# A shorter feed-forward written around PSUM, and a last token group split in two, in a state-space + mixture-of-experts + feed-forward decoder layer

## The chip, the cores and the metric

The kernel runs on one core of one Trainium2 chip. The metric is device time in microseconds (us) of one execution. The time of the kernel before is the median of three executions. The engines are named as in the profile: PE (matmul, with PEld for its weight loads), DVE (vector), ACT (scalar/activation), POOL (GpSimd) and SP (here only a DMA queue). They run side by side and meet through semaphores.

## What is computed

```python
# x (32, 64, 128), ctx_512 (32, 64, 64) gate weights, itok (32, 64, 64) expert ids 0..7
def _L0_xattn_ref(x, weights, ensembles, proj_in, proj_out):      # 8 experts, 128 -> 256 -> 128
    h = jax.nn.relu(jnp.einsum('edi,bsi->bsed', proj_in, x))
    o = jnp.einsum('eid,bsed->bsei', proj_out, h)
    gate = jnp.einsum('bks,bkse->bse', weights, jax.nn.one_hot(ensembles, E))
    return jnp.einsum('bsei,bse->bsi', o, gate)
def _L0_ffn_ref(x, W1, b1, quantum_phases, quantum_weights_real, quantum_weights_imag, W2, b2):
    hidden = x @ W1 + b1                                          # 128 -> 512
    imag = w_imag * jnp.sin(theta + hidden * 0.1)
    quantum_phase = jnp.cos(theta) * w_real + jnp.sin(theta) * w_imag
    return jax.nn.relu(hidden + quantum_phase * imag * 0.1) @ W2 + b2
x = _layernorm(x + _L0_attn_ref(x, ...))       # diagonal state-space convolution, gelu
x = _layernorm(x + _L0_xattn_ref(x, ...))
x = _layernorm(x + _L0_ffn_ref(x, ...))
```

## The kernel before, in words

The 2048 tokens are four groups `g` of 512 tokens. Features lie on the 128 partitions, so a 512-token tile fills one PSUM bank (128x512 fp32).

**Precision.** A product is made of three fp32r matmuls, `three` (lines 1003 to 1011): high weights times high data, low weights times high data, high weights times low data. "High" is the value rounded to fp32r, "low" what is left. Every operand so needs a high and a low tile.

**Expert stage.** For each group there are 16 blocks (8 experts x 2 halves of 128 hidden features), 64 blocks in all; `n` is the block. PE makes `first_product(n)` into one of three banks `h_ps`; DVE `gate_block(n)` (L844) does relu and the gate into `gated`; ACT `high(n)` (L560) rounds it into `hb_h`; POOL `low(n)` (L435) subtracts it into `hb_l`; PE `second_product(n)` adds three matmuls to the bank `o_ps`. `gated`, `hb_h` and `hb_l` are rings of five; `second_product` runs four blocks behind `first_product` (`LAG`).

**Order.** Each engine walks over slots `t`. In slot `t` it does block `t`, and then whatever other stage is due there: `SLOTS` gives the slot of a stage relative to the group, `LATE` overrides it. So the order on every engine is written out by hand. A wait of one instruction holds all behind it on its engine.

**Around the blocks.** In the first slots DVE makes gate masks and PE sums them; SP stores and reloads gates; groups 1 to 3 get their state-space stage (DVE `multiply` L758, PE `inverse` L985, ACT `gelu`, layer norm, `xt_turn`, `xt_high`, `xt_low`). After a group's experts: `o_evac` (ACT), `o_turn` (four PE transposes), `z2`, `stats2`, `var2`, `norm2` (DVE, with a power on POOL, `rstd2`), `x2_turn` (PE), `x2_high` (ACT), `x2_low` (DVE). All turned tiles share one bank `t_ps`; `before_read` makes each turn wait until the one before has been read.

**Feed-forward.** Four blocks of 128 hidden features per group, `m` = 0 to 15. `f_first` (three matmuls), `f_turn` (ACT L568, PSUM to `turn`, scaled to turns), a rounding (ACT L577 or DVE L853), `f_hid` (ACT L582, the same product from PSUM to SBUF with its bias), `f_frac` (DVE L854), `f_sine` (ACT L587), `f_mix` (DVE L861), `f_high` (ACT L594, for m = 11 to 13 POOL L459), `f_low` (DVE L871), `f_second` (three matmuls, added into `y_ps`). Then `y_evac` (ACT L632), `out_turn`, `z3`, `stats3`, `var3`, `rstd3`, `norm3`, and a store. The last group's feed-forward starts at slot 74 and its `norm3` is in slot 96. `keep_clock` (L946) issues matmuls whose result nobody reads, in the places named by `REST_SLOT` and `REST_LOW`.

Of the kernel before, what the change touches and what calls it, by code (L numbers as in the profile page):

```python
# [33 lines left out]
SLOTS = {  # L34

    "mul_ue": -13, "mul_uo": -11, "mul_ve": -9, "mul_vo": -8, "inverse": -7, "gelu": -7,
    "z1": -6, "stats1": -6, "var1": -5, "rstd1": -5, "norm1a": -4, "norm1b": -3,
    "xt_turn": -2, "xt_high": -2, "xt_low": -1,

    "o_evac": 19, "o_turn": 20, "z2": 21, "stats2": 21, "var2": 21, "rstd2": 21, "norm2": 23, "x2_turn": 25,  # L40
    "x2_high": 23, "x2_low": 26,

    "f_first": 27, "f_turn": 29, "f_hid": 30, "f_frac": 30, "f_sine": 31, "f_mix": 33, "f_high": 34,
    "f_low": 35, "f_second": 37,

    "y_evac": 51, "out_turn": 54, "z3": 53, "stats3": 56, "var3": 57, "rstd3": 59, "norm3": 60,
}
# [4 lines left out]
LATE = {
    1: {"y_evac": 65, "out_turn": 67, "z3": 66, "stats3": 67, "var3": 71, "rstd3": 70, "norm3": 71},
    2: {"mul_ue": 17, "mul_uo": 18, "mul_ve": 19, "mul_vo": 20, "inverse": 21, "gelu": 21, "z1": 22,
        "stats1": 22, "var1": 23, "rstd1": 23, "norm1a": 24, "norm1b": 25, "xt_turn": 27, "xt_high": 27, "xt_low": 29,
        "y_evac": 79, "out_turn": 82, "z3": 85, "stats3": 89, "var3": 90, "rstd3": 92, "norm3": 91},
    3: {"mul_ue": 21, "mul_uo": 22, "mul_ve": 23, "mul_vo": 24, "inverse": 26, "gelu": 25, "z1": 27,
        "stats1": 35, "var1": 36, "rstd1": 37, "norm1a": 38, "norm1b": 39, "xt_turn": 43, "xt_high": 43, "xt_low": 45,
        "o_turn": 68, "z2": 68, "stats2": 68, "var2": 69, "rstd2": 69, "norm2": 70, "x2_turn": 73,
        "x2_high": 71, "x2_low": 72, "f_first": 74, "f_turn": 76, "f_hid": 77, "f_frac": 77, "f_sine": 78,  # L60
        "f_mix": 79, "f_high": 83, "f_low": 81, "f_second": 83, "y_evac": 91, "out_turn": 88, "z3": 91,
        "stats3": 93, "var3": 94, "rstd3": 95, "norm3": 96},
# [1134 lines left out]
```

## Time and profile before

| | |
|---|---|
| time, median of 3 (lowest to highest) | 213.53 us (212.05 to 214.72) |
| the profiled execution: time, span | 213.42 us, 211.5 us |
| busy in the span | PE 174.8 us (83%), DVE 176.2 us (83%), POOL 144.9 us (69%), ACT 125.6 us (59%) |
| mean granted TensorE clock | 0.961 |
| first gate block, block 28, block 48 | start at 37.5, 102.6, 140.1 us |
| last matmul of the expert stage | starts at 178.0 us |
| bytes from and to HBM | 11.09 MB read, 1.10 MB written |

The span runs from the first to the last instruction, final store included; 1.9 us of the execution lie outside it. A busy share counts the whole span: the part up to 37.5 us is preparation, then blocks run until 178.2 us, and 33.3 us are left for what follows the last block. Matmuls overlap each other, so their busy time is not the number of columns they stream; the distance between two starts is.

### The profile page before, as it was taken

Reading aid. Unit: us, or ns where it says so; the run is one execution under the profiler, and the core shown is the slowest. Engines: PE = TensorE matmul, PEld = TensorE weight load, DVE = VectorE, ACT = ScalarE, POOL = GpSimd, SP = SyncE. Lnnn points to the kernel's source line nnn. Section 1 sums busy time; section 2 is a strip of 40 time slices with the busy share of each in tenths; the row PEclk is TensorE's granted clock in tenths of the full one; section 3 lists DMA queues with packets and bytes.
Section 4 is the critical chain, followed back from the end, with each engine's and each line's share of the span. In section 5 each row is a group of like instructions: output and inputs, shape, how many; then the busy total and the mean of one; then the engine's idle time right before and its main releaser. Section 6 shows DMA issues by size and latency. Waiting matters only on the chain.

```text
span 211.5 us, 2573 instructions
## 1 busy us (share of the span) xinstructions
PE 174.8 (83%) x716; PEld 116.4 (55%) x716; DVE 176.2 (83%) x379; ACT 125.6 (59%) x225; POOL 144.9 (69%) x141
## 2 busy tenths in 40 slices
PE   0786998899999894976999969999975998789650
PEld 0333535356374563652887858888854765456330
DVE  7899777498699899794568999998999787978991
ACT  5579322454426543234599479789546878649733
POOL 7799546987547999764869986989755981162422
PEclk9999559999999999999999999999999699999997
DMA  4990000028045005999800000000000010001002
GB/s 99 405 398 5 2 0 2 0 81 122 0 80 122 6 1 105 134 178 198 152 33 0 0 0 3 2 2 0 0 0 5 0 50 0 0 2 50 2 0 99
DMA packets 5502, 12.34 MB, mean 58 GB/s; under 512 B 472, under 2 KB 600, under 8 KB 5232
## 3 DMA queue, kind: packets, MB, share of 16 engines
q1 hardware_dynamic: 5488, 12.18, 23.8%
q8 instruction: 5, 0.08, 0.1%
q14 instruction: 9, 0.07, 0.1%
HBM read 11.09 MB, written 1.10 MB: 58 GB/s over the span
## 4 chain that ended last, share of the span: by engine, by line
DVE 21%; PE 20%; POOL 10%; issue 10%; ACT 3%; POOLq 0%; ACTq 0%; DVEq 0%
POOL hb_l L435 7%; PE bank L1011 6%; PE bank L1006 6%; PE bank L1007 5%; DVE scr L844 4%; DVE stat L763 3%; POOL rs L425 3%; DVE tbuf L854 2%; DVE tbuf L758 1%; DVE tbuf L861 1%; DVE act_l L871 1%; DVE scr L915 1%; DVE uv L758 1%; DVE scr L782 1%; DVE ppow L782 1%
## 5 line engine op out<-in xcount | busy, mean ns | idle before, releaser
L435 POOL TENSOR_TENSOR hb_l<-scr,hb_h 128x512 fp32r<-128x512 f32 x64 | 92.6, 1460 | 24.3 <-ACT hb_h L560 24.1
L560 ACT ACTIVATE hb_h<-scr 128x512 fp32r<-128x512 f32 x64 | 39.9, 629 | 41.5 <-DVE scr L844 41.3
L844 DVE SCALAR_TENSOR_TENSOR scr<-bank,gbuf 128x512 f32<-128x512 f32 x64 | 43.5, 684 | 18.5 <-PE bank L1011 15.8
L425 POOL TENSOR_TENSOR rs<-ve,nhalf 128x4 f32<-128x4 f32 x11 | 13.2, 1200 | 23.4 <-DVE ve L777 23.4
L1006 PE MATMUL bank<-xt_h,win_h 128*128 128x512 f32 x64 | 27.1, 423 | 0.5 <-ACT xt_h L553 0.5
L1011 PE MATMUL bank<-xt_l,win_h 128*128 128x512 f32 x64 | 25.7, 401 | 0.8 <-DVE xt_l L794 0.8
L1006 PE MATMUL bank<-hb_h,wout_h 128*128 128x512 f32 x64 | 25.6, 400 | 0.1
L1007 PE MATMUL bank<-xt_h,win_l 128*128 128x512 f32 x64 | 25.3, 396 | 0.0
L1011 PE MATMUL bank<-hb_l,wout_h 128*128 128x512 f32 x64 | 25.3, 395 | 0.0
L1007 PE MATMUL bank<-hb_h,wout_l 128*128 128x512 f32 x64 | 25.2, 394 | 0.0
L1006 PEld LDWEIGHTS bank<-xt_h,win_h 128*128 128x128 f32 x64 | 12.1, 190 | 11.1 <-issue 4.1
L854 DVE SCALAR_TENSOR_TENSOR tbuf<-scr,tbuf 128x512 f32<-128x512 f32 x16 | 15.6, 976 | 2.0 <-ACT scr L577 1.6
L738 DVE SCALAR_TENSOR_TENSOR gbuf<-gbuf 128x512 f32<-128x512 int32 x16 | 15.5, 974 | 0.3 <-issue 0.3
L861 DVE SCALAR_TENSOR_TENSOR tbuf<-tbuf,cff 128x512 f32<-128x512 f32 x16 | 14.6, 915 | 0.2 <-ACT tbuf L587 0.2
L871 DVE SCALAR_TENSOR_TENSOR act_l<-tbuf,act_h 128x512 fp32r<-128x512 f32 x16 | 13.4, 836 | 1.5 <-POOL act_h L459 1.4
L1011 PEld LDWEIGHTS bank<-xt_l,win_h 128*128 128x128 f32 x64 | 12.2, 190 | 4.0 <-DVE xt_l L794 1.2
L1006 PEld LDWEIGHTS bank<-hb_h,wout_h 128*128 128x128 f32 x64 | 12.3, 192 | 3.6 <-ACT scr L601 1.0
L946 PE MATMUL bank<-win_h 128*128 128x512 f32 x46 | 12.7, 414 | 1.6 <-ACT uv L493 1.6
L1007 PEld LDWEIGHTS bank<-hb_h,wout_l 128*128 128x128 f32 x64 | 12.3, 192 | 2.7
L1011 PEld LDWEIGHTS bank<-hb_l,wout_h 128*128 128x128 f32 x64 | 12.2, 190 | 2.7
L1007 PEld LDWEIGHTS bank<-xt_h,win_l 128*128 128x128 f32 x64 | 12.2, 191 | 1.9
L935 PE MATMUL bank<-xs,scr 64*128 64x512 f32 x32 | 10.7, 752 | 1.2 <-ACT tbuf L493 1.2
(188 smaller groups left out, 346.8 us busy)
## 6 DMA issues: line engine op xcount, KB each, us to landing
gbuf<-gates SPq DMA_DIRECT2D x6, 1024.0 KB, 12.4
xs<-in_x_dram SPq DMA_DIRECT2D x2, 512.0 KB, 5.0
gbuf<-in_w_in_dram SPq DMA_DIRECT2D x1, 1024.0 KB, 7.4
gbuf<-in_w_out_dram SPq DMA_DIRECT2D x1, 1024.0 KB, 10.5
...
```

What stands on the lines that cost most here:

```text
L425: tt(rs[o][:, :], ve[o][:, :], nhalf[:, :], ALU.pow).then_inc(s_power[k], 1)
L435: tt(hb_l[:, n % RING, :], gated[n % RING], hb_h[:, n % RING, :].bitcast(F32), ALU.subtract) \
L560: av(hb_h[:, n % RING, :], gated[n % RING], ACT.Copy).then_inc(S["hi"], 1)
L738: stt(mask[n % MR], ids[:, GT * a:GT * (a + 1)], float(e), gws[:, GT * a:GT * (a + 1)], ALU.is_equal, ALU.mult).then_inc(S["mask"], 1)
L844: stt(gated[n % RING], h_ps[n % HR], 0.0, gate_g[g % NGB][:, e * GT:(e + 1) * GT], ALU.max, ALU.mult).then_inc(S["gated"], 1)
L854: stt(turn[m % FB], whole[m % 2], ROUND, turn[m % FB], ALU.subtract, ALU.subtract) \
L861: stt(hid[f], turn[f], cff[:, f:f + 1], hid[f], ALU.mult, ALU.add).then_inc(S["mix"], 1)
L871: stt(act_l[:, m % AR, :], hid[m % FB], 0.0, act_h[:, m % AR, :].bitcast(F32), ALU.max, ALU.subtract).then_inc(S["al"], 1)
L946: mm(dst, win_h[:, 0:P], win_h[:, 0:GT], start=True, stop=True)
L1006: mm(dst, wh, vh, start=first, stop=False)
L1007: mm(dst, wl, vh, start=False, stop=False)
L1011: return mm(dst, wh, vl, start=False, stop=last)
```

## The change

It has two parts.

**Feed-forward.** The first product stays in its PSUM bank until the mix. `f_whole` replaces `f_turn` and the rounding: one ACT instruction from PSUM into an int32 tile. `f_frac` reads the PSUM bank again and subtracts that integer. The sine takes its phase as a bias. `f_mix` adds the product straight from PSUM; `f_hid` is gone. `f_relu` puts relu and bias into an fp32 tile. `f_high`, `f_low` and the split of W2 into high and low are gone: `f_second` is one fp32 matmul with the fp32 weights `w2_sb`.

**Last group in two parts.** Group 3's experts and all that comes after them run in two parts of 256 tokens (`PARTS`): 48 blocks of 512 and 32 of 256 tokens, 80 slots; 20 feed-forward blocks, the last eight 256 wide. The last part's turned tiles lie in `h_ps[2]`, its output sum in `o_ps`. `x2_h` and `x2_l` have two buffers. The output is stored in five pieces instead of four. The order is given in quarter slots (`AT`, `Q = 4`), and of the `keep_clock` matmuls in and after the expert stage three stay (`REST`, unit 345) instead of 28.

```diff
-SLOTS = { ... }
-F_STEP = (4, 4, 2, 1)
-LATE = { ... }
+Q = 4
+AT = {
...
+    "inverse": (37, 89, 104),
+    "xt_turn": (57, 114, 177),
+    "o_evac": (74, 135, 197, 262, 328),
+    "o_turn": (83, 151, 214, 273, 339),
+    "z2": (84, 148, 218, 272, 334),
+    "norm2": (93, 157, 243, 289, 353),
+    "x2_turn": (102, 169, 255, 307, 360),
+    "x2_high": (93, 161, 259, 300, 356),
+    "x2_low": (99, 168, 264, 311, 362),
+    "f_first": (109, 127, 141, 163, 178, 192, 220, 240, 277, 286, 301, 313, 330, 340, 348, 349, 365, 372, 376, 377),
+    "f_whole": (110, 122, 142, 157, 174, 189, 223, 253, 279, 290, 303, 311, 332, 343, 351, 355, 369, 370, 376, 381),
+    "f_frac": (115, 131, 144, 159, 179, 200, 236, 256, 285, 298, 312, 321, 339, 348, 356, 364, 373, 377, 381, 384),
+    "f_sine": (115, 134, 146, 165, 181, 196, 229, 265, 288, 297, 312, 326, 339, 348, 361, 364, 376, 378, 382, 384),
+    "f_mix": (126, 135, 154, 170, 188, 211, 239, 276, 295, 303, 319, 327, 344, 349, 362, 365, 378, 382, 388, 390),
+    "f_relu": (124, 140, 150, 172, 188, 216, 232, 278, 298, 310, 322, 334, 345, 353, 364, 373, 381, 383, 387, 389),
+    "f_second": (134, 150, 166, 182, 204, 238, 272, 300, 309, 321, 333, 345, 357, 366, 375, 384, 384, 388, 392, 396),
+    "y_evac": (177, 297, 344, 382, 392),
+    "out_turn": (188, 314, 346, 386, 430),
+    "norm3": (224, 351, 371, 436, 438),
...
 }
+    PARTS = ((0, 0, TG), (1, 0, TG), (2, 0, TG), (3, 0, TH), (3, TH, TG))
+    MOE = PARTS
+        F_BANK = (1, 2) * (FW // 2) + (1, 2, 1, 2, 4, 1, 2, 4)
-        REST_SLOT = {70: 3, 72: 5, 78: 10, 87: 4}
-        REST_LOW = {9: 4, 12: 2}
+        REST = {345: 3}
...
-                av(turn[f], f_ps(m), ACT.Identity, bias=tbias[:, f:f + 1], scale=0.1 * INV_TWO_PI)
-                av(whole[m % 2], turn[f], ACT.Copy, bias=ROUND).then_inc(S["whole"], 1)
-                av(hid[f], f_ps(m), ACT.Identity, bias=fc[:, 3 * FB + f:3 * FB + f + 1]).then_inc(S["fev"], 1)
+                av(piece(whole, m), f_ps(m), ACT.Identity, bias=tbias[:, f:f + 1], scale=0.1 * INV_TWO_PI) \
+                    .then_inc(S["whole"], 1)
-                av(turn[m % FB], turn[m % FB], ACT.Sin, scale=-TWO_PI_BELOW).then_inc(S["sine"], 1)
+                av(f_cols(turn, m), f_cols(turn, m), ACT.Sin, bias=sbias[:, f:f + 1], scale=TWO_PI_SAFE) \
+                    .then_inc(S["sine"], 1)
-                av(act_h[:, m % AR, :], hid[m % FB], ACT.Relu).then_inc(S["ah"], 1)
+                av(piece(act_f, m), f_cols(turn, m), ACT.Relu, bias=fc[:, 3 * FB + f:3 * FB + f + 1]) \
+                    .then_inc(S["relu"], 1)
...
-                stt(turn[m % FB], whole[m % 2], ROUND, turn[m % FB], ALU.subtract, ALU.subtract) \
+                stt(f_cols(turn, m), f_ps(m), 0.1 * INV_TWO_PI, piece(whole, m), ALU.mult, ALU.subtract) \
                     .then_inc(S["frac"], 1)
-                stt(hid[f], turn[f], cff[:, f:f + 1], hid[f], ALU.mult, ALU.add).then_inc(S["mix"], 1)
+                stt(f_cols(turn, m), f_cols(turn, m), cff[:, f:f + 1], f_ps(m), ALU.mult, ALU.add) \
+                    .then_inc(S["mix"], 1)
-                stt(act_l[:, m % AR, :], hid[m % FB], 0.0, act_h[:, m % AR, :].bitcast(F32),
-                    ALU.max, ALU.subtract).then_inc(S["al"], 1)
...
-                    pe.wait_ge(S["fev"], m - 1)
+                if F_BANK[m] in F_BANK[:m]:
+                    pe.wait_ge(S["mix"], max(k for k in range(m) if F_BANK[k] == F_BANK[m]) + 1)
...
-                three(y_ps, w2_h[:, w], w2_l[:, w], act_h[:, r, :], act_l[:, r, :], f == 0, f == FB - 1,
-                      (S["al"], m + 1), REST_LOW.get(m, 0)) \
-                    .then_inc(S["fout"], 1)
+                mm(y_cut(p), w2_sb[:, w], piece(act_f, m), start=f == 0, stop=f == FB - 1).then_inc(S["fout"], 1)
```

## Rows read from the trace of the kernel before

**Rows 1.** Stages: us, busy (instructions) of five engines, granted clock, DMA share, GB/s.
```profile
72.30:102.60 30.30, 24.60 (x112) 15.90 (x111) 23.88 (x48) 12.14 (x22) 23.30 (x18) 1.00 0.69 118
102.60:140.10 37.50, 35.60 (x162) 28.85 (x162) 33.32 (x60) 29.64 (x52) 31.11 (x24) 1.00 0.09 19
140.10:178.20 38.10, 34.07 (x146) 26.74 (x145) 33.77 (x61) 26.84 (x49) 27.25 (x20) 0.96 0.02 8
178.20:211.50 33.30, 20.66 (x85) 12.91 (x84) 26.14 (x75) 19.84 (x37) 10.20 (x10) 0.96 0.06 24
```
**Rows 2.** Waits of the whole span: who waited for whom, us in total, times, longest.
```profile
DVE scr L844 <- PE bank L1011: 15.8, 16, 2.9
...
PE bank L985 <- DVE scr L890: 2.6, 1, 2.6
```
**Rows 3.** Groups by form, DVE: out<-in, shapes, count | busy us, mean ns | idle before.
```profile
L844 DVE SCALAR_TENSOR_TENSOR scr<-bank,gbuf 128x512 f32<-128x512 f32 x64 | 43.5, 684 | 18.5 <-PE bank L1011 15.8 <-issue 1.9 <-ACT hb_h L560 0.7
...
L854 DVE SCALAR_TENSOR_TENSOR tbuf<-scr,tbuf 128x512 f32<-128x512 f32 x16 | 15.6, 976 | 2.0 <-ACT scr L577 1.6
...
L861 DVE SCALAR_TENSOR_TENSOR tbuf<-tbuf,cff 128x512 f32<-128x512 f32 x16 | 14.6, 915 | 0.2 <-ACT tbuf L587 0.2
L871 DVE SCALAR_TENSOR_TENSOR act_l<-tbuf,act_h 128x512 fp32r<-128x512 f32 x16 | 13.4, 836 | 1.5 <-POOL act_h L459 1.4
...
L821 DVE TENSOR_TENSOR xt_l<-bank,xt_h 128x256 fp32r<-128x256 f32 x2 | 0.8, 419 | 1.0 <-ACT xt_h L553 1.0
```
**Rows 4.** Groups by form, ACT.
```profile
L560 ACT ACTIVATE hb_h<-scr 128x512 fp32r<-128x512 f32 x64 | 39.9, 629 | 41.5 <-DVE scr L844 41.3
...
L568 ACT ACTIVATE tbuf<-bank,tbias 128x512 f32<-128x512 f32 x16 | 10.8, 673 | 0.0
...
L594 ACT ACTIVATE act_h<-tbuf 128x512 fp32r<-128x512 f32 x13 | 8.1, 622 | 2.8 <-DVE tbuf L861 2.8
...
L553 ACT ACTIVATE xt_h<-bank 128x256 fp32r<-128x256 f32 x2 | 0.7, 380 | 2.6 <-PE bank L1015 2.6
```
**Rows 5.** Groups by form, POOL.
```profile
L435 POOL TENSOR_TENSOR hb_l<-scr,hb_h 128x512 fp32r<-128x512 f32 x64 | 92.6, 1460 | 24.3 <-ACT hb_h L560 24.1
...
L414 POOL TENSOR_TENSOR w_l<-scr,w_h 128x512 fp32r<-128x512 f32 x2 | 3.5, 1736 | 0.0
...
L392 POOL TENSOR_TENSOR scr<-ppow,scr 128x256 f32<-128x256 f32 x1 | 0.7, 725 | 0.1
```
**Rows 6.** Order of time, PE: start us, us; L966 is one fp32 product, then fp32r ones.
```profile
42.00 1.12 PE L966 MATMUL bank<-gbuf,scr 64*128 64x512 f32 x2 [0.98 <-DVE gbuf L738]
43.05 0.50 PE L1006 MATMUL bank<-xt_h,win_h 128*128 128x512 f32 x1
43.38 0.40 PE L1007 MATMUL bank<-xt_h,win_l 128*128 128x512 f32 x1
43.62 0.40 PE L1011 MATMUL bank<-xt_l,win_h 128*128 128x512 f32 x1
```
**Rows 7.** Order of time, PE: four transposes of 128 columns, then a product.
```profile
126.33 0.63 PE L1015 MATMUL bank<-ident,scr 128*128 128x128 f32 x4 [1.77 <-DVE scr L782]
126.71 0.47 PE L1006 MATMUL bank<-act_h,w_h 128*128 128x512 f32 x1
```
**Rows 8.** Order of time, PE, after its longest wait between 104 and 178 us.
```profile
163.70 0.50 PE L1011 MATMUL bank<-x_l,w_h 128*128 128x512 f32 x1 [2.20 <-DVE x_l L904]
...
165.01 0.63 PE L1006 MATMUL bank<-hb_h,wout_h 128*128 128x512 f32 x1
165.43 0.63 PE L1007 MATMUL bank<-hb_h,wout_l 128*128 128x512 f32 x1
```
**Rows 9.** Order of time: last expert matmul, last y_evac, the final store's issue.
```profile
178.01 0.39 PE L1011 MATMUL bank<-hb_l,wout_h 128*128 128x512 f32 x1
...
202.51 0.69 ACT L632 ACTIVATE scr<-bank,fc 128x512 f32<-128x512 f32 x1 [1.32 <-PE bank L1011]
...
208.61 0.33 SPq L326 DMA_DIRECT2D out_dram<-scr  x1
```

More of the change, by code:

```diff
@@ L21 @@
 TWO_PI_BELOW = 6.283185
+TWO_PI_SAFE = 6.283183
 EPS = 1e-5
@@ L27, in view @@
     return bass.AP(ap.tensor, ap.offset + shift, [list(ap.ap[0])] + [list(d) for d in dims])
[L34 to L47, printed above, removed]
@@ L48 @@
-MULS = ("mul_ue", "mul_uo", "mul_ve", "mul_vo")
-PER_BLOCK = {"f_first", "f_turn", "f_hid", "f_frac", "f_sine", "f_mix", "f_high", "f_low", "f_second"}
-F_STEP = (4, 4, 2, 1)
[L52 to L62, printed above, removed]
@@ L212, in s4d_moe_ffn_decoder @@
             "oev ot z2 stats2 var2 rstd2 xn2 x2t x2h x2l "
-            "fin turn whole fev frac sine mix ah ahp al fout "
+            "fin whole frac sine mix relu fout "
             "yev yt z3 stats3 var3 rstd3 res resd")
@@ L259, in s4d_moe_ffn_decoder, with own, tiles_in, due @@
-        LAST_SLOT = slot("norm3", G - 1)
-        TB = 11
-        TE = 14
-        ROUND_DVE = (8, 9, 10, 12, 13, 14, 15)
+        def own(k, p):
+            return k + (PARTS[p][0] % 2 if k == 2 else 0)
+        def tiles_in(k, p):
+            return range(TG) if k == 0 else tiles_of(p)
+        FIRST = {stage: G - len(at) for stage, at in AT.items() if len(at) < G and stage not in ("consts", "w1_low")}
+        FIRST.update({"mask": MR, "spread": 3, "spread_copy": 3})
+        def due(stage, u):
+            return [i + FIRST.get(stage, 0) for i, at in enumerate(AT[stage]) if at == u]
@@ L596, in _ @@
[L596 to L608 removed]
+                    act.wait_ge(S["fout"], piece_free(AR, m) + 1)
@@ L908, in _ @@
+                for p in due("x2_low", u):
+                    dve.wait_ge(S["x2h"], p + 1)
+                    if p >= 2:
+                        dve.wait_ge(S["fin"], FB * (PARTS[p][0] - 1))
+                    g = PARTS[p][0]
+                    tt(cut(x2_l[g % 2], p), cut(turn_ps(p), p), cut(x2_h[g % 2], p).bitcast(F32), ALU.subtract) \
+                        .then_inc(S["x2l"], 1)
+                for m in due("f_mix", u):
                     f_mix(m)
-                if (m := due("f_frac", t)) is not None:
+                for m in due("f_frac", u):
@@ L1134, in _ @@
+                for p in due("out_turn", u):
+                    before_read("out_turn", p)
+                    pe.wait_ge(S["yev"], p + 1)
+                    turn4(turn_ps(p), y_sb, "yt", tiles_of(p))
+                for m in due("f_first", u):
                     f_first(m)
-                if (m := due("f_second", t)) is not None:
+                for m in due("f_second", u):
                     f_second(m)
```

444 lines of the change are left out of this document (226 added, 218 removed).

## The prediction, made before the changed kernel was run

> **What bounds the kernel now.** I read the stage table first, because the page's shares (PE 83%, DVE 83%) average over stages with different limits. From block 28 to the end of the experts, 102.6 to 178.2 us, PE and DVE are both busy nine tenths of the time and the DMA share is below 0.1 [rows 1]. Overlapping matmuls make PE's busy time ambiguous, so I counted columns. Two 512-column fp32r matmuls start 0.24 us apart in one row [rows 6]; over a run of them the step is 0.228. A product of three takes 0.684 us, an expert block (two products) 1.37. In 102.6 to 140.1 PE has 20 blocks, five `f_first`, three `f_second` and three sets of transposes (0.38 to the next start [rows 7], taken as 0.44): 27.4 + 3.4 + 2.1 + 1.3 = 34.2 us of 37.5. In 140.1 to 178.2 it has 36 expert products (16 first, 20 second, for `LAG`), six `f_first`, five `f_second`, three sets: 24.6 + 4.1 + 3.4 + 1.3 = 33.4 of 38.1. So this stretch is bound by PE with 8.0 us of gaps, of which the 2.2 us wait for `x_l`, and about 2 us lost to the slow clock behind it, are the largest [rows 8]. The wait table agrees: DVE's gate op waits for PE 15.8 us in all [rows 2].
>
> From 72.3 to 102.6 it is another matter: 2.5 us per block, PE busy 24.6 of 30.3 us [rows 1], because DVE's multiplies and norms come late and PE stands in its queue behind them, 2.6 us once in front of an `inverse` [rows 2].
>
> From 178.2 on there is a chain for one group of 512 tokens; DVE is busiest, 26.1 of 33.3 us [rows 1]. It runs through out-projection, norm, four feed-forward blocks to the last `y_evac` at 202.5, norm, and the store issued at 208.6, 2.9 us before the end [rows 9].
>
> **Feed-forward, DVE, ACT, POOL.** `f_frac` and `f_mix` take 0.98 and 0.92 us; the gate op, which has one operand in PSUM, takes 0.68 [rows 3]. I give the new ones 0.68, or 0.42 at 256 columns (the row of that width [rows 3]). `f_low` (0.84) goes. A full block so costs DVE 1.37 us instead of 2.73 and sometimes a rounding; ACT 0.67 + 0.62 + 0.62 (whole, relu and, by the same width, sine) instead of those with one more 0.67 and often a second pass [rows 4]. The W2 low pass, 1.74 us of POOL, goes from the crowded slot 15 [rows 5]. Cost while PE is the bound: nothing is gained directly; it shrinks the gaps. In the tail it is on the path.
>
> **Feed-forward, PE.** The second product becomes one fp32 matmul. L966 is an fp32 product of 512 columns and 128-column weights: it starts at 42.00, the next matmul at 43.05, and that one needs 0.33 instead of 0.23 until its successor starts [rows 6]. So its price in the stream is 1.05 + 0.10 = 1.16 us against 0.684: **+0.47 us** a block, against the change. Half-width: the streaming part (0.85) halves, the exposed loads stay, about 0.73 against 0.36. Its bounds: nothing exposed, 0.85; everything exposed, 1.16. I take 1.16, since the row is the same type and shape of weights.
>
> The Trainium skill (page "FP8 and Floating Point Precision", section TensorE Precision Notes) counts true FP32 as four passes; and its page "TensorE: Matmul & The Clock Gate" (Part 2, what each phase is for) says that the queue pulls weight loads ahead of matmuls in flight. By these two alone a product would cost four passes and hide its loads, some 3 us less over ten blocks; the row shows the loads in the open.
>
> **Half-width blocks.** 32 blocks of 256 columns replace 16 of 512. PE: 0.12 us a matmul if columns bound it; 128-column transposes with a weight load each start 0.09 to 0.11 apart [rows 7], so the load just fits under 256 columns. Bounds: 0.107 (columns only) and 0.19 (the load's own duration if not overlapped, which the transposes speak against). I take 0.12: 0.72 us a block, 23.0 for all against 21.9. DVE 0.42, ACT 0.38 [rows 3, 4], POOL 0.73 [rows 5] per block, all within 0.72 to 0.75. POOL is as near to the limit as PE.
>
> **PE up to the last expert product.** Slots 28 to 47 now: 20 blocks 27.4, four `f_first` 2.7, four `f_second` 4.6, five sets of transposes 2.2 = 36.9. From slot 48: 32 half `first_product` 11.5, four full and 32 half `second_product` 14.2, seven `f_first` and one half 5.2, six `f_second` 7.0, transposes 1.8 = 39.7. Together 76.6 against 67.6. Gaps: DVE's load in this stretch falls from 67.1 us [rows 1] to about 58 (nine blocks less 0.84 + 0.5 each, plus 2.5 for narrow gate ops), so I cut the 8.0 us of gaps to 5. They don't vanish: `f_first` now waits for the mix two blocks back, since the bank is held until then (before: until `f_hid`), and behind it in PE's queue wait the expert products; and with 256 columns the three `h_ps` banks cover half the time. Bounds 2 and 10.
>
> Before slot 28: `inverse` of group 2 moves from slot 21 behind slot 22, so that PE does a block while DVE makes `z2`, and POOL loses its 1.74. I take 2.0 us off, bounds 0 and 4. T0, the end of the experts: 102.6 - 2.0 + 76.6 + 5 = **182.2 us**, 4 us later than before.
>
> **The tail.** I walked the queues from T0 in the order of `AT`. Behind the last expert product PE does m10's `f_second` (1.1), then the transposes of the last part; z2, statistics and power bring `var2` to 3.7 and the power to 4.7. But DVE has z3 of group 2 (unit 348) ahead of `norm2` (353), and z3 waits for m11's `f_second`, `y_evac`, `out_turn`: `norm2` ends at 6.8, `x2_turn` at 7.6, and `x2_low`, behind group 2's statistics and one fraction, at 9.3. `f_first` of m16 follows; ACT then has whole, sine, relu of four narrow blocks (0.35 to 0.38 each) and 1.65 us of group 2's `norm3` between; m19 waits for m16's mix (its bank), so the last relu ends at 16.6 and the last `f_second` at 17.5. `y_evac`, `out_turn`, z3, statistics: 20.0; power and shift 21.2; norm 21.6; store 2.9 as before. **24.5 us**, against 33.3. Bounds: 21.5 (no foreign work between `var2` and `x2_low`, no bank wait) and 28 (slow clock throughout; PE carries some 10 us of work there, a third of it on the path).
>
> **Sum.** Span 182.2 + 24.5 = 206.7 against 211.5; with 1.9 outside the span 208.6, set at **208.5 us**. The profiled execution took 213.42, the median is 213.53, so no correction: -2.4%.
>
> **The rivals.**
> *A, the tail's gain comes without the price (203 us).* The fp32 loads hide (-3.1 over ten blocks before T0), and gaps shrink to 3 (-2): 203.4. For it: DVE's load falls by a seventh, and slot 28 could come earlier still. Against: rows 6.
> *B, no gain (214 us).* Gaps stay at 8 (+3), nothing is won before slot 28 (+2), the tail is 25: 214. For it: narrower work leaves less slack for the same waits. This is the "same" case.
> *C, slower: the half-width blocks are bound by the ring, not by PE.* With three banks, `first_product(n)` waits for the gate op of n-3. Where DVE does a norm or two feed-forward ops in a row (1.4 to 2.4 us) PE, which has banks for about 2.2 us instead of 4, stands. At 1.45 us a slot, the old POOL rate for a full block [rows 5], against my 1.24 (39.7 / 32) plus gaps of 0.1, the 32 slots cost 0.1 x 32 = 3.5 more; it needs 1.50 to reach 213.5 and 1.63 to be 2% slower. At 1.65 the time is 218.5.
> *D, slower by the clock.* After 2.2 us of idle PE, matmuls started 0.42 apart instead of 0.23, at 1.2 instead of 2.4 GHz [rows 8]. 25 filling matmuls are taken out. If about 20 us of the half-width stage and tail ran at the low level, +9.5 us of PE work on the path, the time is 218; +5 us needs eleven. The Trainium skill (page "TensorE: Matmul & The Clock Gate", section Loop structure matters more than you think) says that matmuls stay warm only back to back and that a long wait between them makes the next run cold; it speaks against taking the fill out. In the half-width stage PE has work almost always, so I count this as small before T0.
>
> **How the numbers follow.** Forecast (206 to 211.5) 0.43; A (199 to 206) 0.25; B (211.5 to 217) 0.19; C and D (above 217) 0.09 and 0.04. Measurement of this kernel tells about 2% from no change: below 209.3 is faster, above 217.8 slower. Faster is A and two thirds of the forecast, 0.53; slower is nearly all of C and D, 0.12; the rest, 0.35, same. Range 201 to 216: it leaves out the lowest quarter of A and the top of B, C and D.
>
> **What would show it.** Right: T0 near 182 with PE's `f_second` 1.05 us or more from its start to the next matmul; half-width matmuls 0.12 apart; L854's and L861's successors near 0.68; tail 24 to 25 us. Wrong: T0 before 179 (A, gaps or slot 28), PE idle behind DVE in slots 48 to 79 (C), a granted clock under 0.9 there (D). The weakest terms are the gaps (5, from 2 to 10) and the walk through the tail.

## The result and the profile after

The changed kernel takes 200.92 us (median of 4, 199.12 to 201.5) against 213.42 us (212.05 to 214.72) beside it: ratio 0.940 [0.932, 0.949], 6.0% faster. The prediction was 208.5 us with a range of 201 to 216. The direction was right, the size was not: the time lies just below the range, nearest to rival A (203 us).

Stages of the changed kernel, columns as in [rows 1]. The stretches are the 30.3 us ahead of block 28, blocks 28 to 48, 48 to the end of the experts, and the tail:

```profile
67.20:97.50 30.30, 28.31 (x128) 18.50 (x127) 27.32 (x55) 14.32 (x28) 25.35 (x18) 1.00 0.50 93
97.50:135.30 37.80, 37.40 (x169) 29.18 (x168) 29.00 (x58) 25.61 (x45) 28.97 (x25) 1.00 0.21 39
135.30:173.80 38.50, 37.31 (x247) 32.02 (x247) 30.81 (x85) 28.05 (x63) 27.04 (x37) 1.00 0.02 8
173.80:199.00 25.20, 13.36 (x57) 8.42 (x55) 14.70 (x58) 17.35 (x42) 4.89 (x9) 0.86 0.09 32
```

From block 28 to the end of the experts PE is now busy 74.7 of 76.3 us (before 69.7 of 75.6 [rows 1]), and DVE only 59.8 (before 67.1). In the tail DVE's 26.1 us have become 14.7, and ACT, with 17.4, is the busiest engine. (The first stretch is as long as that of [rows 1], which holds blocks 16 to 27; here block 16 starts at 72.2, so those blocks take 25.3 us.)

The operations of the feed-forward and of the blocks, whole and half width; columns as in [rows 3]:

```profile
L883 DVE SCALAR_TENSOR_TENSOR scr<-bank,gbuf 128x512 f32<-128x512 f32 x48 | 32.4, 683 | 8.9 <-PE bank L1040 7.5 <-issue 1.1
L883 DVE SCALAR_TENSOR_TENSOR scr<-bank,gbuf 128x256 f32<-128x256 f32 x32 | 12.6, 414 | 2.8 <-PE bank L1040 2.8
L891 DVE SCALAR_TENSOR_TENSOR tbuf<-bank,scr 128x512 f32<-128x512 f32 x12 | 8.2, 682 | 1.0 <-ACT scr L611 1.0
L898 DVE SCALAR_TENSOR_TENSOR tbuf<-tbuf,consts,bank 128x512 f32<-128x512 f32 x12 | 8.9, 740 | 4.0 <-ACT tbuf L618 4.0
...
L618 ACT ACTIVATE tbuf<-tbuf,consts 128x512 f32<-128x512 f32 x12 | 8.6, 714 | 0.9 <-DVE tbuf L891 0.9
L627 ACT ACTIVATE acts<-tbuf,fc 128x512 f32<-128x512 f32 x12 | 8.6, 718 | 5.2 <-DVE tbuf L898 5.2
L627 ACT ACTIVATE acts<-tbuf,fc 128x256 f32<-128x256 f32 x8 | 4.0, 503 | 0.7 <-DVE tbuf L898 0.7
...
L483 POOL TENSOR_TENSOR hb_l<-scr,hb_h 128x256 fp32r<-128x256 f32 x32 | 23.1, 738 | 9.9 <-ACT hb_h L601 9.8
```

DVE's prices were 0.68 and 0.42, as forecast, with 0.74 for the mix. POOL's 0.74 is right too. ACT's sine and relu, which now carry a bias, take 0.71 and 0.72, half-width 0.50; forecast were 0.62 and 0.35 to 0.38. The sine of the kernel before, the same function on the same shape without a bias operand, took 0.63:

```profile
L587 ACT ACTIVATE tbuf<-tbuf 128x512 f32<-128x512 f32 x16 | 10.0, 627 | 2.1 <-DVE tbuf L854 2.0
```

PE in order of time: the end of an expert product, the fp32 `f_second` (L1130; one product has two records), four transposes and an fp32r product; then half-width steps:

```profile
112.71 0.39 PE L1040 MATMUL bank<-hb_l,wout_h 128*128 128x512 f32 x1
112.93 1.02 PE L1130 MATMUL bank<-acts,w_sb 128*128 128x512 f32 x2
113.79 0.60 PE L1044 MATMUL bank<-ident,scr 128*128 128x128 f32 x4
114.15 0.47 PE L1036 MATMUL bank<-xt_h,win_h 128*128 128x512 f32 x1
...
139.84 0.28 PE L1037 MATMUL bank<-xt_h,win_l 128*128 128x256 f32 x1
139.96 0.28 PE L1040 MATMUL bank<-xt_l,win_h 128*128 128x256 f32 x1
```

From 112.93 to 113.79 are 0.86 us, and the transposes behind it take 0.36 to the next start, against 0.38 in [rows 7]. The prediction's price was 1.16. The half-width step is the predicted 0.12.

For the experiments all profiled executions are laid out by the same marks: block 0, block 28, the end of the experts T0 (0.2 us after the start of the last expert matmul), the end. In some executions, of several kernels, PE's slow stretch in the preparation was shorter or absent (3.4 us instead of 10.2 in three of them), and block 0 then started at 35.6 to 35.9 us instead of 37.2 to 37.8; so stages are compared from block 0 on.

| kernel | block 0 | 0 to 28 | 28 to T0 | tail | from block 0 | median time |
|---|---|---|---|---|---|---|
| before | 37.5 | 65.1 | 75.6 | 33.3 | 174.0 | 213.42 |
| after | 37.7 | 59.8 | 76.3 | 25.2 | 161.3 | 200.92 |
| x1 new feed-forward, whole groups | 35.7 | 60.2 | 78.1 | 31.9 | 170.2 | 207.39 |
| x2 before, stages moved by whole slots | 37.8 | 65.2 | 75.5 | 33.4 | 174.1 | 213.49 |
| x5 before, early order in quarter slots | 37.2 | 61.0 | 77.2 | 33.3 | 171.5 | 210.65 |
| x9 before, one `x2_low` a slot earlier | 37.5 | 65.3 | 74.9 | 33.3 | 173.5 | 212.89 |
| x3 after + POOL pass of W2 | 37.3 | 60.6 | 76.3 | 25.3 | 162.2 | 201.25 |
| x7 after + third DVE op per block | 35.6 | 60.3 | 78.7 | 26.9 | 165.9 | 203.97 |
| x6 after, `f_second` in three fp32r | 35.8 | 60.3 | 75.4 | 25.6 | 161.3 | 198.63 |
| x11 after, gate spread over 128 rows | 35.9 | 59.2 | 76.3 | 26.0 | 161.5 | 199.14 (one) |
| x4 after, `norm3` of group 2 late | 37.5 | 59.9 | 76.4 | 23.2 | 159.5 | 198.6 |
| x8 x4 + filling matmuls | 37.7 | 59.8 | 76.3 | 23.4 | 159.5 | 199.44 |
| x10 x4 + `norm2` ahead of `z3` | 35.8 | 60.3 | 76.3 | 25.0 | 161.6 | 200.24 |

Kernels with identical work before block 28 (after, x4, x6, x7, x8, x10) give 59.8 to 60.3 there, so half a microsecond is what this table tells apart: 59.8 to 59.9 where the preparation was long, 60.3 where it was short. A median can mix executions of both kinds, so for differences of 2 us and less the stages count.

### The profile page after: what moved, and what is told of

Its sections match the earlier page's. It is cut to its first block, busy times and chain, and to the rows that moved or that the text cites. A ratio compares the mean times of both kernels' runs of the same rounds, so it can differ in the third digit from the quotient of the medians.

```text
span 199.0 us, 2818 instructions
## 1 busy us (share of the span) xinstructions
PE 172.1 (86%) x791; PEld 117.2 (59%) x791; DVE 156.9 (79%) x386; ACT 118.8 (60%) x234; POOL 134.4 (68%) x156
## 4 chain that ended last, share of the span: by engine, by line
PE 45%; POOL 14%; DVE 14%; issue 14%; ACT 11%; POOLq 0%; DVEq 0%; ACTq 0%
POOL hb_l L483 13%; PE bank L1036 8%; PE bank L1040 7%; PE bank L1037 7%; PE bank L996 5%; PE bank L1130 4%; PE bank L1015 4%; DVE scr L883 3%; PE bank L976 3%; PE bank L965 2%; PE bank L1044 2%; ACT tbuf L534 2%; DVE uv L792 2%; DVE tbuf L792 2%; PE bank L1008 2%
## 5 line engine op out<-in xcount | busy, mean ns | idle before, releaser
L483 POOL TENSOR_TENSOR hb_l<-scr,hb_h 128x512 fp32r<-128x512 f32 (+1 forms) x80 | 89.4, 1135 | 26.7 <-ACT hb_h L601 26.4
L601 ACT ACTIVATE hb_h<-scr 128x512 fp32r<-128x512 f32 (+1 forms) x80 | 42.2, 540 | 38.5 <-DVE scr L883 38.2
L883 DVE SCALAR_TENSOR_TENSOR scr<-bank,gbuf 128x512 f32<-128x512 f32 (+1 forms) x80 | 45.0, 575 | 11.8 <-PE bank L1040 10.3
L1036 PE MATMUL bank<-xt_h,win_h 128*128 128x512 f32 (+1 forms) x80 | 32.5, 406 | 0.8 <-ACT xt_h L593 0.5
L1036 PE MATMUL bank<-hb_h,wout_h 128*128 128x512 f32 (+1 forms) x80 | 28.5, 356 | 0.1
L1040 PE MATMUL bank<-hb_l,wout_h 128*128 128x512 f32 (+1 forms) x80 | 28.1, 351 | 0.0
L1040 PE MATMUL bank<-xt_l,win_h 128*128 128x512 f32 (+1 forms) x80 | 28.0, 350 | 0.0
L1037 PE MATMUL bank<-xt_h,win_l 128*128 128x512 f32 (+1 forms) x80 | 27.8, 347 | 0.0
L1037 PE MATMUL bank<-hb_h,wout_l 128*128 128x512 f32 (+1 forms) x80 | 27.7, 347 | 0.0
L1130 PE MATMUL bank<-acts,w_sb 128*128 128x512 f32 (+1 forms) x40 | 17.9, 547 | 0.3 <-ACT acts L627 0.3
L627 ACT ACTIVATE acts<-tbuf,fc 128x512 f32<-128x512 f32 (+1 forms) x20 | 12.6, 632 | 5.9 <-DVE tbuf L898 5.9
L618 ACT ACTIVATE tbuf<-tbuf,consts 128x512 f32<-128x512 f32 (+1 forms) x20 | 12.6, 628 | 1.4 <-DVE tbuf L891 1.4
## 6 DMA issues: line engine op xcount, KB each, us to landing
scr<-in_w_dram SPq DMA_DIRECT2D x1, 256.0 KB, 10.7
```

Of the source, the lines that this page charges most:

```text
L483: tt(hb_l[:, n % RING, w], gated[n % RING][:, w], hb_h[:, n % RING, w].bitcast(F32), ALU.subtract) \
L601: av(hb_h[:, n % RING, w], gated[n % RING][:, w], ACT.Copy).then_inc(S["hi"], 1)
L618: av(f_cols(turn, m), f_cols(turn, m), ACT.Sin, bias=sbias[:, f:f + 1], scale=TWO_PI_SAFE) \
L627: av(piece(act_f, m), f_cols(turn, m), ACT.Relu, bias=fc[:, 3 * FB + f:3 * FB + f + 1]) \
L883: stt(gated[n % RING][:, w], h_ps[n % HR][:, w], 0.0, gate_g[g % NGB][:, e * GT + a * P:e * GT + b * P], ALU.max, ALU.mult).then_inc(S["ga ...
L1036: mm(dst, wh, vh, start=first, stop=False)
```

## The experiments

The forecast missed in three places: block 28 came 3.1 us earlier than forecast, the fp32 product cost 0.86 instead of 1.16, and the gaps behind block 28 were 2.7 us instead of 5. The runs ask for the cause of each, then for what the split brings, and what is left in the tail. Each expectation names its own two theories.

### x1: the new feed-forward and the order, without the split

Four whole groups, 64 blocks; the positions of the change up to the last group, whose stages keep their distance.

```diff
...
-    PARTS = ((0, 0, TG), (1, 0, TG), (2, 0, TG), (3, 0, TH), (3, TH, TG))
+    PARTS = ((0, 0, TG), (1, 0, TG), (2, 0, TG), (3, 0, TG))
...
-        F_BANK = (1, 2) * (FW // 2) + (1, 2, 1, 2, 4, 1, 2, 4)
+        F_BANK = (1, 2) * 6 + (1, 2, 4, 5)
```

> The new feed-forward alone: four groups of 512 tokens to the end, no part of 256; the order of the changed kernel carried over to full slots, two more h_ps banks for the last feed-forward. Theory 1 (the feed-forward carries most of the gain: lighter DVE and ACT close the gaps and shorten the last group's feed-forward): 204 to 207 us, the split being worth 3 to 6. Theory 2 (the split carries it, since only the split shortens the chain behind the last expert product): 209 to 213 us. The end of the expert stage should in both be within 2 us of the changed kernel's 173.8 us, since the number of columns is the same.

Measured: 207.39 us (206.48 to 208.09), ratio 0.9725 [0.967, 0.978]. From block 0 on, feed-forward and order together are worth 3.8 us (174.0 to 170.2): 4.9 before block 28, 1.4 in the tail, less 2.5 behind block 28. Between x1 and after lie another 8.9, of which 6.7 are in the tail and 1.8 between block 28 and T0; by the medians it is 6.5 us, and 2.0 of the difference is that x1's profiled execution had the short preparation. The time lies just above what the first theory expected. From block 0 the expert stage ends at 138.3 us, 2.2 later than in after.

The 1.8 us are not shown to be the split's. In x1 PE stands once before the transposes of group 2's normed tile, and its clock is at the lower level from 153.3 to 156.7:

```profile
152.97 0.83 PE L1044 MATMUL bank<-ident,ppow 128*128 128x128 f32 x4 [3.09 <-DVE ppow L818]
```

In after the same wait is 0.7 us. It belongs to x1's own positions, which were carried over and not fitted.

The tail of x1 in stretches, cut where its clock changes (columns as in [rows 1]):

```profile
174.00:180.60 6.60, 3.92 (x18) 2.09 (x17) 5.39 (x24) 3.74 (x8) 2.21 (x3) 1.00 0.06 22
180.60:187.40 6.80, 6.11 (x16) 4.09 (x14) 3.19 (x12) 3.70 (x8) 1.21 (x2) 0.50 0.05 17
187.40:190.80 3.40, 1.23 (x3) 0.30 (x2) 2.57 (x4) 3.40 (x7) 0.00 (x0) 1.00 0.23 80
190.80:197.60 6.80, 5.49 (x6) 1.80 (x6) 1.53 (x3) 3.17 (x6) 0.00 (x0) 0.50 0.00 0
```

The granted clock is the number behind the five engines: for 13.6 of these 23.6 us PE has the lower level, and in them it is the busiest engine (6.1 and 5.5 of 6.8 us). So part of what the split brings in the tail may be that PE's work is smaller there, when the clock is low, and not only that a chain of 256 columns is shorter. No run separates the two shares.

### x2 and x5: where the 5.3 us before block 28 come from

x2 moves the disputed stages of the kernel before by whole slots; x5 gives it quarter slots and the change's own positions for the state-space stages of groups 1 to 3 and for group 0's `o_evac` to `x2_low`. The feed-forward stays the old one in both.

```diff
+    0: {"x2_low": 24},
...
     2: {"mul_ue": 17, "mul_uo": 18, "mul_ve": 19, "mul_vo": 20,
-        "inverse": 21, "gelu": 21, "z1": 22,
+        "inverse": 22, "gelu": 21, "z1": 22,
...
-    3: {"mul_ue": 21, "mul_uo": 22, "mul_ve": 23, "mul_vo": 24, "inverse": 26, "gelu": 25, "z1": 27,
+    3: {"mul_ue": 21, "mul_uo": 19, "mul_ve": 23, "mul_vo": 21, "inverse": 26, "gelu": 25, "z1": 26,
...
```

> The kernel before with only the order of slots 19 to 26 as in the change (inverse of group 2 one slot later, group 3's multiplies earlier, x2_low of group 0 in slot 24); old feed-forward, no split. Theory 1 (block 28 comes 5 us earlier in the changed kernel because PE no longer stands before an inverse whose input is late): block 28 starts at 98 to 100 instead of 102.6 us, and the time is 209 to 211. Theory 2 (it comes from the W2 low pass that POOL no longer makes): block 28 stays at 102 to 103, time 213.

Measured for x2: 213.49 us, ratio 1.0004 [0.998, 1.003], block 28 at 103.0. Nothing. The wait in front of the `inverse` of group 2 didn't go; it grew:

```profile
86.69 3.49 PE L986 MATMUL bank<-tbuf,gmat 128*64 128x512 f32 x8 [3.54 <-DVE scr L891]
```

Group 0's `z2` (L891), for which it waits, itself starts at 86.0 instead of 83.7, behind what was moved ahead of it. In whole slots the stages can't be placed as in the change, so this run decided nothing about the order, only that "one slot later" isn't it. Its numbers are those of the second theory, but it did not touch POOL's pass, so it is no evidence for that either.

```diff
+Q = 4
+EARLY = {
+    "mul_ue": (13, 68, 86), "mul_uo": (21, 76, 78), "mul_ve": (29, 75, 95), "mul_vo": (33, 80, 86),
+    "inverse": (37, 89, 104), "gelu": (37, 84, 99), "z1": (41, 89, 105), "stats1": (41, 90, 119),
...
+OUT0 = {"o_evac": 74, "o_turn": 83, "z2": 84, "stats2": 84, "var2": 85, "rstd2": 87, "norm2": 93, "x2_turn": 102,
+        "x2_high": 93, "x2_low": 99}
```

> The kernel before, old feed-forward and no split, but with the quarter-slot positions of the change for the state-space stages of groups 1 to 3 and for group 0 from o_evac to x2_low (so z2 of group 0 stands ahead of two multiplies of group 3, which the whole-slot version could not express). Theory 1 (the 5 us before block 28 are order alone): block 28 at 97.5 to 98.5 us, time 208 to 210. Theory 2 (they need the light feed-forward or the missing W2 work): block 28 at 101 or later, time 212 to 214.

Measured for x5: 210.65 us (210.44 to 211.18), ratio 0.989 [0.984, 0.995]. Block 28 comes after 61.0 us instead of 65.1, at 98.2, as the first theory has it; the time is above its 208 to 210. PE's waits in front of the two `inverse`, in the kernel before, in x5 and in after:

```profile
84.41 1.94 PE L985 MATMUL bank<-tbuf,gmat 128*64 128x512 f32 x8 [2.65 <-DVE scr L890]
...
97.08 1.51 PE L985 MATMUL bank<-uv,gmat 128*64 128x512 f32 x6 [1.85 <-DVE x_l L904]
```
```profile
83.53 1.94 PE L1003 MATMUL bank<-tbuf,gmat 128*64 128x512 f32 x8 [0.86 <-DVE scr L908]
...
93.23 1.51 PE L1003 MATMUL bank<-uv,gmat 128*64 128x512 f32 x6 [0.24 <-DVE x_l L922]
```
```profile
83.73 1.94 PE L1015 MATMUL bank<-tbuf,gmat 128*64 128x512 f32 x8 [1.46 <-DVE scr L919]
...
92.52 1.51 PE L1015 MATMUL bank<-uv,gmat 128*64 128x512 f32 x6 [0.24 <-DVE x_l L934]
```

Both waits shrink, the second, behind `x_l`, to about an eighth; together they lose 3.4 us. The order alone gives 4.1 of the 5.3 us. Of these 1.6 are given back behind block 28 (77.2 against 75.6 us), where the feed-forward and the other norms of x5 keep the old whole slots.

### x3: the POOL pass of W2 put back

```diff
+                if u == 60:
+                    pool.wait_ge(S["w2"], 16)
+                    tt(w2_l[:, :], w2_sb[:, :], w2_sb[:, :], ALU.subtract)
```

> The changed kernel with one POOL subtraction of 128x512 put back in slot 15, where the low half of W2 was made. Nobody reads it. Theory 1 (order): block 28 moves by less than 1 us, time 200.9 to 201.9. Theory 2 (POOL's chain of slots 14 to 20 was the limit): block 28 moves by 1.7 us or more and the time with it, 202.6 or above.

Measured: 201.25 us (201.22 to 201.3), ratio 0.944 [0.940, 0.948]. Block 28 is at 60.6 instead of 59.8 after block 0. The op took 1.49 us of POOL, against 1.74 in the mean of its two like before [rows 5], and about half of it came through: 0.7 to 0.8 against the executions with the same long preparation. If it adds to what x5 gave, this makes 4.9 of the 5.3 us; the rest is below what the table tells apart.

### x7: the third DVE operation put back

```diff
+                dve.wait_ge(S["mix"], m + 1)
+                stt(dump[:, 0:GT if m < FW else GT // 2], f_cols(turn, m), 0.0, f_cols(turn, m),
+                    ALU.max, ALU.subtract)
```

> The changed kernel with a third DVE operation of the block's width behind every f_mix, two SBUF operands, written to a tile that nobody reads: DVE's load of the old f_low comes back, PE's and ACT's work stays. Theory 1 (the gaps of PE in the expert stage shrank because DVE's load fell): PE's gaps from block 28 to the end of the experts grow by 2 to 4 us and the tail by 2 to 3, time 205 to 208. Theory 2 (the finer order alone closes the gaps, DVE has room enough): the end of the experts moves by less than 1 us and only the tail grows, time 202 to 204.

Measured: 203.97 us (203.22 to 205.11), ratio 0.958 [0.952, 0.964]. The two stretches from block 28 to T0:

```profile
95.90:135.10 39.20, 38.60 (x174) 29.92 (x174) 33.29 (x63) 26.87 (x47) 30.27 (x26) 1.00 0.21 39
135.10:174.50 39.40, 36.88 (x242) 31.11 (x241) 34.14 (x91) 26.91 (x60) 28.14 (x37) 1.00 0.02 8
```

DVE's load is 67.4 us, the same as before the change (67.1). The stretch takes 78.7 us instead of 76.3 and the tail 1.7 us more. The time falls into the second theory's range, but block 0 came 2.1 us early in this execution, and the expert stage grew by 2.4 us, as the first has it (its 2 to 3 us for the tail were not quite reached). Taking 73.6 us of columns (76.6 of the prediction less ten times 0.30), the gaps are 2.7 us with the light DVE and 5.1 with the old load; before they were 8.0. So the load is worth 2.4 of the 5.3 us between before and after. Of the rest some 1.6 are the low clock from 164.4 to 167.8 us in the kernel before, an estimate: some eight matmuls there start 0.43 us apart instead of 0.23 [rows 8]. PE's waits of more than 0.1 us in the stretch add up to 5.9 us before, 1.6 in after and 3.0 in x7.

### x9: one wait taken away in the kernel before

```diff
     2: {...
+        "x2_low": 57,
```

> The kernel before with one step moved: DVE's x2_low of group 2 from slot 58 to slot 57, ahead of a feed-forward mix and of gate block 58 in DVE's queue. Theory 1 (the 2.2 us in which PE waits for x_l at 161 us and the 3.4 us of low clock behind it are one loss of about 4 us, and the changed kernel's smaller gaps are in good part this wait gone): the expert stage ends 2 to 4 us earlier, time 209.5 to 211.5. Theory 2 (PE would wait anyway, for DVE's gate ops): less than 1 us, 212.5 to 213.5.

Measured: 212.89 us, ratio 0.997 [0.993, 1.001]. The 2.2 us wait for `x_l` [rows 8] is gone, and so is the low clock behind it (granted 1.00 from 164 to 168 us; before 0.50 from 164.4 to 167.8). But PE stands before the next two `f_first`, 1.96 and 1.09 us where the kernel before has one wait of 0.50 there:

```profile
169.02 0.39 PE L1012 MATMUL bank<-hb_l,wout_h 128*128 128x512 f32 x1
171.36 0.50 PE L1007 MATMUL bank<-x_h,w_h 128*128 128x512 f32 x1 [1.96 <-ACT tbuf L583]
...
174.82 0.50 PE L1007 MATMUL bank<-x_h,w_h 128*128 128x512 f32 x1 [1.09 <-ACT tbuf L583]
```

So the wait and the slow clock that the prediction had named as the largest gaps, some 4 us, were worth 0.5, no more than the table tells apart. PE's waits between block 28 and T0 add up to 6.2 us, against 5.9 before: the idle time moved to `f_first`, whose bank `f_hid` (ACT, L583) has to free.

### x6: the second product as three fp32r matmuls

On W1's halves in place of W2, the low activations left out, so that only PE's work changes; the output is not the layer's.

```diff
-                mm(y_cut(p), w2_sb[:, w], piece(act_f, m), start=f == 0, stop=f == FB - 1).then_inc(S["fout"], 1)
+                three(y_cut(p), w1_h[:, w], w1_l[:, w], piece(act_f, m), piece(act_f, m), f == 0, f == FB - 1) \
+                    .then_inc(S["fout"], 1)
```

> The changed kernel with the second feed-forward product again as three fp32r matmuls, each on the fp32r-rounded activations and on W1's halves in place of W2: the low part of the activations and the right weights are left out, the shapes and waits stay. Theory 1 (a 512-column fp32 product costs 0.86 us in the stream, three fp32r ones 0.684, and PE bounds the expert stage): the expert stage ends 1.7 us earlier (ten blocks), time 198.5 to 199.5. Theory 2 (the gaps absorb it): less than 0.7 us, 200.2 to 201.2.

Measured: 198.63 us (198.51 to 198.89), ratio 0.933 [0.928, 0.937]. From block 28 to T0 it takes 75.4 us, 0.9 less than after; ten products at 0.857 less 0.684 make 1.7, so about half came through. From block 0 to the end it is the same 161.3 us, with a tail that ran at the lower clock from 180.5 us on. The median of 198.63 lies in the first theory's range mostly by luck: block 0 came at 35.8 us instead of 37.7. So the fp32 product costs the expert stage about a microsecond; what it costs in the tail, this run can't tell.

### x11: the fp32 product with 128 rows

The row on which the price of 1.16 rested [rows 6] is a product with 64-row weights between products with 128 rows. Here the same product takes all 128 rows (the gates of group 0 then come out different).

```diff
-                mm(bc_ps[e], ones[0:L, :], mask[e % MR][0:L, :], start=True, stop=True).then_inc(S["bc"], 1)
+                mm(bc_ps[e], ones[:, :], mask[e % MR][:, :], start=True, stop=True).then_inc(S["bc"], 1)
```

> The changed kernel with the gate spread (the fp32 product that the price of 1.16 us was read from) over all 128 rows instead of 64, so that group 0's gates are sums over both halves of the mask: outputs of group 0 are not the layer's. Theory 1 (weights on 64 rows between weights on 128 rows can't be loaded ahead, and this is what the old row showed): its matmuls start 0.43 us apart, the next fp32r matmul's spacing behind it falls from 0.34 to 0.23, its price is 0.86 us. Theory 2 (the wait for the mask in front of it exposes the loads): spacing stays 0.53 and 0.52. Total time within 1 us of 200.9.

Measured, one execution: 199.14 us; its block 0 came 1.8 us earlier than in after. PE in order of time:

```profile
43.61 0.39 PE L1040 MATMUL bank<-hb_l,wout_h 128*128 128x512 f32 x1
43.84 1.02 PE L996 MATMUL bank<-gbuf,scr 128*128 128x512 f32 x2
44.29 0.80 PE L1036 MATMUL bank<-xt_h,win_h 128*128 128x512 f32 x1
44.93 0.40 PE L1037 MATMUL bank<-xt_h,win_l 128*128 128x512 f32 x1
```

The fp32 product is two records, started at 43.84 and 44.27; the start of 44.29 lies inside it and is not used. From 43.84 to the second matmul behind it, at 44.93, are 1.09 us, against 1.38 from 42.00 to 43.38 in [rows 6]. Less one step of 0.23 that is 0.86 us, where [rows 6] gives 1.15 (the prediction's 1.16). This is the price of L1130.

The other theory, that the wait in front exposes the loads, falls with a row of the kernel before that has no wait in front of it and takes 1.06 and 0.33 us, as [rows 6] does:

```profile
45.33 1.12 PE L966 MATMUL bank<-gbuf,scr 64*128 64x512 f32 x2
46.39 0.50 PE L1006 MATMUL bank<-xt_h,win_h 128*128 128x512 f32 x1
46.72 0.40 PE L1007 MATMUL bank<-xt_h,win_l 128*128 128x512 f32 x1
```

Block 28 of x11 comes 59.2 us after block 0, against 60.3 in the other executions with a short preparation: four such products lie between them, and four times 0.3 us is about what came off.

### x4, x8 and x10: what is left in the tail

Three rows of PE, two of ACT and two of DVE in after, around its longest gap behind T0:

```profile
184.45 0.39 PE L1036 MATMUL bank<-x_h,w_h 128*128 128x256 f32 x1 [0.21 <-DVE tbuf L898]
184.67 0.28 PE L1037 MATMUL bank<-x_h,w_l 128*128 128x256 f32 x1
...
187.60 0.35 PE L1036 MATMUL bank<-x_h,w_h 128*128 128x256 f32 x1 [2.54 <-DVE tbuf L898]
...
184.50 1.64 ACT L582 ACTIVATE scr<-scr,shift,rs 128x128 f32<-128x128 f32 x4
186.04 0.50 ACT L627 ACTIVATE acts<-tbuf,fc 128x256 f32<-128x256 f32 x1
...
184.31 0.75 DVE L891 SCALAR_TENSOR_TENSOR tbuf<-bank,scr 128x256 f32<-128x256 f32 x2
186.97 0.48 DVE L898 SCALAR_TENSOR_TENSOR tbuf<-tbuf,consts,bank 128x256 f32<-128x256 f32 x1 [1.91 <-ACT tbuf L618]
```

ACT does the four operations of group 2's `norm3` (L582) while the feed-forward of the last part waits for a relu and a sine behind them; then comes the mix of m16 at 186.97, which gives its bank to m19. x4 moves that norm behind the last `y_evac`:

```diff
-    "norm3": (224, 351, 371, 436, 438),
+    "norm3": (224, 351, 393, 436, 438),
```

> The changed kernel with group 2's last norm (four ACT instructions, 1.65 us) moved in ACT's queue from unit 371 to 393, behind the last y_evac. Theory 1 (the 2.8 us in which PE stands before m19's first product come from these four, which hold the relu and the sines of the last part): 1 to 1.7 us less, 199.2 to 199.9. Theory 2 (the tail hangs on DVE or on the norm and store at the end): no change, or slower by up to 1 us, because the four now stand before the last norms.

Measured: 198.6 us (197.17 to 199.3), ratio 0.930 [0.924, 0.937]; the tail is 23.2 us instead of 25.2, more than the 1 to 1.7 us expected.

```profile
184.47 0.39 PE L1036 MATMUL bank<-x_h,w_h 128*128 128x256 f32 x1 [0.22 <-DVE tbuf L898]
...
186.08 0.36 PE L1036 MATMUL bank<-x_h,w_h 128*128 128x256 f32 x1 [0.98 <-DVE tbuf L898]
```

m19 starts 1.5 us earlier. The low clock that after has from 188.7 to 192.1 is gone too; it falls only at 195.1, behind PE's last transposes (191.1).

x8 adds six matmuls nobody reads in that place (`REST = {345: 3, 377: 6}`).

> The kernel with group 2's last norm late, and six more keep_clock matmuls before m19's first product. Theory 1 (the clock falls behind PE's idle stretch at 185 us and costs up to 1 us behind it): no low-clock stretch between 185 and 193 us, time 0.3 to 0.8 us below that kernel's 198.6. Theory 2 (that stretch is not there any more with the late norm, or is off the path): within 0.3 us of 198.6.

Measured: 199.44 us (197.54 to 200.13), ratio 0.935 [0.927, 0.944], tail 23.4. The median is 0.8 us above x4's, outside what either theory expected, but from block 0 on both take 159.5 us. With the norm moved there was no low stretch left to fill.

x10 moves on x4's base group 2's `z3` and statistics behind the last part's `norm2`.

```diff
-    "z3": (187, 312, 348, 391, 401),
-    "stats3": (197, 317, 354, 392, 405),
-    "var3": (211, 329, 358, 397, 411),
+    "z3": (187, 312, 354, 391, 401),
+    "stats3": (197, 317, 363, 392, 405),
+    "var3": (211, 329, 363, 397, 411),
```

> The kernel with group 2's last norm late, and DVE's z3, stats3 and var3 of group 2 moved behind norm2 and x2_low of the last part (units 354, 363, 363 instead of 348, 354, 358). Theory 1 (in the tail the last part's norm and x2_low stand in DVE's queue behind work that nothing waits for, 1.5 us or more): x2_low of the last part starts 1 us or more earlier and the time is 0.5 to 1.5 us below the 198.6 of that kernel, 197.1 to 198.1. Theory 2 (ACT's sines and relus of the third part set the pace, and x2_low only waits longer for its turn): within 0.4 us of 198.6.

Measured: 200.24 us, ratio 0.9385 [0.933, 0.944]; tail 25.0 against x4's 23.2. DVE and PE of x10:

```profile
177.72 0.60 DVE L818 TENSOR_SCALAR scr<-scr,mv,rs 128x128 f32<-128x128 f32 x2
...
180.72 0.42 DVE L934 TENSOR_TENSOR x_l<-bank,x_h 128x256 fp32r<-128x256 f32 x1 [1.47 <-ACT x_h L654]
181.13 0.48 DVE L898 SCALAR_TENSOR_TENSOR tbuf<-tbuf,consts,bank 128x256 f32<-128x256 f32 x1
181.53 0.86 DVE L797 BATCH_NORM_STATS2 stat<-scr 128x6 f32<-128x128 f32 x4
...
184.51 0.39 PE L1036 MATMUL bank<-x_h,w_h 128*128 128x256 f32 x1 [1.61 <-DVE tbuf L898]
```

The norm (L818) starts 5.3 us behind T0 instead of 5.9, but `x_l` gains nothing (8.3 both times): it waits 1.47 us for `x_h`. ACT, which makes `x_h` at 180.32, is busy without a gap from 178.03 on, first with the four norm operations of group 1 (1.64 us), then with an `f_relu` and an `f_whole`. And the statistics now stand between two feed-forward operations, so that m18's first product comes 12.1 us behind T0 instead of 10.7. That is slower than both theories had it. The delay on which the prediction's walk put most weight, DVE's foreign work before `x2_low`, was no lever; group 1's norm in ACT's queue stands there in its place, and no run moves it.

## Why the prediction missed

By stages the forecast was: block 28 at 100.6, T0 at 182.2, span 206.7. Measured: 97.5, 173.8, 199.0. The miss of 7.7 us is 3.1 + 3.0 + 2.3 before T0, less 0.7 in the tail.

**Before block 28: sized too small.** The step "I take 2.0 us off, bounds 0 and 4" failed, and its upper bound with it: 5.1 us came off the start of block 28. It looked only at the `inverse` of group 2 and at POOL's pass. The second wait, 1.85 us in front of the `inverse` of group 3, behind group 0's `x_l`, was not counted, although the diff moves `x2_low` and the multiplies around it. x5 shows the order alone at 4.1 us, x3 the POOL pass at 0.7 to 0.8.

**Price of the fp32 product: the wrong row.** 1.16 us from [rows 6] against 0.857; ten products before T0, 3.0 us. The step "the row is the same type and shape of weights" was false: the row's weights have 64 rows. x11 gives the same instruction 128 rows, and the extra 0.3 us go; the wait in front of it was not the cause. The lower bound, 0.85, was right. The Trainium skill (page "FP8 and Floating Point Precision", section TensorE Precision Notes) counts four passes for true FP32; at 512 columns and 2.4 GHz that is an estimate of 0.853, and the trace agrees with 0.857. The price also agrees with the rule of the Trainium skill's page "TensorE: Matmul & The Clock Gate" (Part 2, what each phase is for) that weight loads are pulled ahead of matmuls in flight: 0.857 leaves no room for a load in the open. The prediction set both aside for a row in which the loads were in the open.

**Columns and half-width steps: right.** 0.12 us a step; 76.6 us less 3.0 for the product leave 73.6, and with 2.7 of gaps make the 76.3 measured. This sum would not see an error in the columns that the gaps cancel.

**Gaps: 5 forecast, 2.7 measured.** The step "I cut the 8.0 us of gaps to 5" took the term from DVE's load alone. For the load it was nearly right: x7 puts it back and the gaps grow by 2.4 us, where 3 were forecast. It put at nothing the other 2.9, from 8.0 to 5.1. Of these some 1.6 are the low clock behind the wait for `x_l`, which the changed kernel does not have before T0. That the wait alone was not the cause is shown by x9: it went, with its slow clock, and idle time elsewhere took its place. The fill that is gone is not the cause either: between block 28 and T0 the kernel before has none (its first L946 matmul behind block 28 starts at 181.5 us). Whether the finer order closes the rest, no run here tells.

**Tail: 24.5 forecast, 25.2 measured; that the sum held is luck.** `f_first` of m16 came 8.3 us behind T0, not 9.3; from there to the last `y_evac` it was 10.5 us (182.1 to 192.6), not some 8.2; from there to the end 6.4, not 7.0. Half-width operations of ACT take 0.46 to 0.50, not 0.35 to 0.38, but one behind the other they start 0.35 to 0.40 apart, so this is the smaller part. The larger is `norm3`, which the walk had in ACT's queue but under-sized in effect: PE stood 2.54 us, and the clock fell behind it. x4 takes it off and gains 2.0.

**Rivals.** A described what happened: the loads hide, the gaps are near 3, and "slot 28 could come earlier still". It had 0.25 and should have had more, because the row against it was weak and nothing bounded the early order. B's conditions (gaps of 8, nothing before slot 28) did not occur. C did not: the 32 half-width slots take 38.5 us, 1.20 a slot with all else in them, and PE is busy 37.3 of it. D did not before T0, where the clock is 1.00; in the tail it fell for 3.4 us and again at the end. Even x6, whose tail has the low level from 180.5 us on, 9 us behind T0, needs only 25.6 us there:

```profile
171.50:197.10 25.60, 14.40 (x67) 11.25 (x65) 14.76 (x58) 17.43 (x42) 4.89 (x9) 0.68 0.09 31
```
